# A new order of all engines in a software-pipelined loop, and an output product in two parts

**Trace summary.** One profiled execution on the slowest core, in us unless ns is written; L12 is line 12 of the kernel. 1 busy time (PEld: TensorE's weight loads), 2 busy tenths in 40 slices (PEclk: granted clock), 3 DMA queues, 4 the chain that ended last, 5 costly groups with the idle time before them and its releaser, 6 DMA issues. The chain is left out here.

```text
span 1286.8 us, 31616 instructions
## 1 busy us (share of the span) xinstructions
PE 1137.5 (88%) x9277; PEld 722.8 (56%) x9282; DVE 1083.6 (84%) x2514; ACT 952.8 (74%) x1809; POOL 844.5 (66%) x1663
## 2 busy tenths in 40 slices
PE   5799999999999999999999999999999977557620
PEld 4556666666666666666666666666666643321100
DVE  4888888898989899989898989899989974868874
ACT  4657888888888888888888888888888763524772
POOL 3125776676777776767777777676767655434566
PEclk9999999999999999999999999999999987665555
DMA  4112223222222222222222222222222114759998
GB/s 143 34 38 104 105 105 106 104 103 103 103 103 103 103 103 103 103 103 103 103 103 103 103 103 103 103 103 103 103 103 103 72 72 159 305 199 351 413 419 330
DMA packets 63476, 174.90 MB, mean 136 GB/s; under 512 B 11260, under 2 KB 22468, under 8 KB 63431
## 3 DMA queue, kind: packets, MB, share of 16 engines
q1 hardware_dynamic: 52118, 149.33, 31.2%
q10 hardware_dynamic: 5808, 23.07, 4.4%
q0 software_dynamic: 5504, 1.94, 1.1%
HBM read 69.06 MB, written 101.04 MB: 132 GB/s over the span
## 5 line engine op out<-in xcount | busy, mean ns | idle before, releaser
L1068 DVE SCALAR_TENSOR_TENSOR acc<-xT_all,cw_sb,acc 128x256 f32<-128x256 f32 x768 | 352.1, 518 | 6.4 <-ACT acc L767 6.3
L793 ACT ACTIVATE sg<-TS,bet,gam 128x256 f16<-128x256 f32 x256 | 129.8, 558 | 39.7 <-PE TS L466 20.7
L1401 POOL TENSOR_TENSOR AT<-AT,Wm 128x128 f32<-128x128 f32 x224 | 114.9, 513 | 40.3 <-DVE AT L1094 24.5
L486 PE MATMUL PR<-xT_all,w_sb 128*128 128x256 f32 x512 | 138.6, 395 | 2.7 <-ACT xT_all L731 2.7
L498 PE MATMUL WKB<-w_sb,tS 128*128 128x512 f32 x256 | 137.4, 618 | 0.0
L767 ACT ACTIVATE acc<-xT_all,cb_sb,cw_sb 128x256 f32<-128x256 f32 x256 | 132.8, 594 | 5.3 <-DVE xT_all L1054 3.4
L540 PE MATMUL OB<-th_all,AT 128*128 128x512 f32 x256 | 124.6, 610 | 12.9 <-POOL AT L1401 11.3
L568 PE MATMUL PR<-shT,w_mg_sb 128*64 128x128 f32 x2048 | 128.0, 279 | 6.5 <-ACT shT L776 6.5
L568 PE MATMUL PR<-shT,w_rk_sb 128*64 128x128 f32 x2048 | 125.9, 276 | 0.0
L568 PEld LDWEIGHTS PR<-shT,w_rk_sb 128*64 128x64 f32 x2048 | 110.5, 137 | 25.7 <-issue 25.7
L568 PEld LDWEIGHTS PR<-shT,w_mg_sb 128*64 128x64 f32 x2048 | 112.7, 139 | 18.8 <-issue 12.4
(11 more groups left out here) (266 smaller groups left out, 2773.2 us busy)
## 6 DMA issues: line engine op xcount, KB each, us to landing
xin_all<-in_x SPq DMA_DIRECT2D x32, 1024.0 KB
y_ring<-y_all SPq DMA_DIRECT2D x32, 1024.0 KB, 4.1
y_scratch<-y_all SPq DMA_DIRECT2D x32, 1024.0 KB, 6.1
own<-y_scratch SPq DMA_DIRECT2D x5, 2048.0 KB, 17.4
rows<-y_scratch SPq DMA_DIRECT2D x4, 2048.0 KB
out<-rows ACTq DMA_DIRECT2D x4, 2048.0 KB, 17.4
out<-own ACTq DMA_DIRECT2D x3, 2048.0 KB, 20.5
RX<-RE SPq DMA_DIRECT2D x128, 32.2 KB
```

The source lines that it names most:

```text
L486: i = pe.matmul(PR[:, 0:T], w0_sb[:, blk, :], xT[b][:, blk, HIST:HIST + T], start=(blk == 0), stop=(blk == NB - 1))
L793: nc.scalar.activation(sg[:, blk, :], TX[:, (blk % 2) * T:(blk % 2 + 1) * T], ACT.Sign, scale=gam[:, blk:blk + 1], bias=bet[:, blk:blk + 1 ...
L1068: v.scalar_tensor_tensor(acc[:, blk, :], xT[b][:, blk, i:i + T], cw_sb[:, blk, i:i + 1], acc[:, blk, :], ALU.mult, ALU.add).then_inc(e_con ...
L1401: q.tensor_tensor(late, late, Wm[:, :, l, :].rearrange("p c (n h) -> p c n h", h=h), ALU.add)\
```

**Starting point.**

- measured time: 1287.27 us (1285.68 to 1287.84)
- profiled execution, its own time: 1288.54 us
- its span: 1286.8 us, mean granted clock of TensorE 0.919
- TensorE matmul busy: 1137.5 us (88%)
- VectorE busy: 1083.6 us (84%)
- ScalarE busy: 952.8 us (74%)
- GpSimd busy: 844.5 us (66%)

**Task.**

```python
shift = silu(causal_depthwise_conv(x, conv_w, conv_b))      # 4 taps
rk = shift @ in_proj_w.T ; r, k = rk[..., :64], rk[..., 64:]
u = sigmoid(x @ w0.T @ w1.T + b1) * x
mg = shift @ mem_gate_w.T + mem_gate_b
sel, tau = softplus(mg[..., :64]), sigmoid(mg[..., 64:])
k = k / max(norm(k), 1e-12) * sel ** tau
S[t] = exp(-sel * tau)[:, None] * S[t-1] + k[:, None] * u[None, :]
o[t] = SCALE * r @ S[t]
x = layernorm(x + o + shift * residual_weight)
...
# feed-forward, tile by tile
cluster = argmax(sign(xf) @ cluster_sigs.T); tile = argmax over its 8 tiles
...
x = layernorm(x + (x + out))
```

**Change tried.** Each engine's `step` lists the same operations in another order, with some of them moved to a neighbouring step (`of(2)` in place of `of(3)` and the like); ScalarE's pipeline has three stages in place of four, GpSimd's three in place of two. TensorE's `output` becomes `out_products` (AT products and residual transposes) and `out_reads` (reads of the state). For chunk 0 the products come first, for chunk 1 the reads; the end of chunk 1's reads has an event of its own, `e_r1`, for which VectorE's writes of S and of the decay column wait in place of the whole output. The lines with `ends(...)`, which bear on the first and last steps alone, and the middle of ScalarE's and VectorE's lists are left out below.

```diff
-                    if isinstance(g, int) and g - 3 == NG - 1:
+                        store(*of(3))
+                    if live(g, 2):
+                        spread(*of(2))
+                    if isinstance(g, int) and g - 2 == NG - 1:
                         first_rows()
-                    if live(g, 3):
-                        store(*of(3))
 
...
-                def output(c, k, b):
+                def out_products(c, k, b):
 
                     done(pe, e_res[1], k)
+                    done(pe, e_AT, k)
+                    wait(pe, e_u[c], k)
+                    for h in range(2):
+                        pe.matmul(OB[:, half_cols(h)], AT[:, c, :], th[b][c][:, half_cols(h)], start=(c == 0), stop=False)
+                    for blk in range(NB):
+                        i = pe.matmul(OB[:, blk * P:(blk + 1) * P], zT[b][:, blk, chunk_cols(c)], ident[:],
+                                      is_transpose=True, start=False, stop=(c == 1 and blk % 4 == 3))
+                    if c == 1:
+                        i.then_inc(e_o[c].sem, 1)
+
+                def out_reads(c, k, b):
+
                     pe.wait_ge(d_rx, (k + 1) * 64)
                     if c == 0:
                         earlier(pe, e_S[1], k, 1)
                     else:
                         wait(pe, e_S[0], k)
-                    done(pe, e_AT, k)
-                    wait(pe, e_u[c], k)
-                    for h in range(2):
-                        pe.matmul(OB[:, half_cols(h)], AT[:, c, :], th[b][c][:, half_cols(h)], start=True, stop=False)
                     for h in range(2):
                         rows = chunk_rows(h)
-                        pe.matmul(OB[:, half_cols(h)], RX[rows, c, 0:CH], S[c][rows, :], start=False, stop=False)
-                    for blk in range(NB):
-                        i = pe.matmul(OB[:, blk * P:(blk + 1) * P], zT[b][:, blk, chunk_cols(c)], ident[:],
-                                      is_transpose=True, start=False, stop=(blk % 4 == 3))
-                    i.then_inc(e_o[c].sem, 1)
+                        i = pe.matmul(OB[:, half_cols(h)], RX[rows, c, 0:CH], S[c][rows, :], start=(c == 1), stop=(c == 0))
+                    i.then_inc(e_o[c].sem if c == 0 else e_r1.sem, 1)
 
...
+                    if live(g, 3):
+                        after(e_at0[1], g - 4)
+                        scores(*of(3))
+                    if live(g, 1):
+                        after(e_xev[1], g - 1)
+                        fill(2, *of(1))
+                    if live(g, 2):
+                        after(e_th[2], g - 2)
+                        squares_sum(*of(2))
+                    if live(g, 3):
+                        after(e_th[3], g - 2)
+                        k_turned(*of(3))
                     if live(g, 1):
                         after(e_xs, g - 2)
                         after(e_kk, g - 2)
                         after(e_rr, g - 2)
                         t_blocks(0, *of(1))
-                        after(e_km, g - 5)
+                        after(e_xev[2], g - 1)
                         fill(3, *of(1))
                         t_blocks(1, *of(1))
                     if live(g, 3):
                         t_blocks(2, *of(1))
                     if live(g, 4):
                         after(e_xev[3], g - 1)
                         y_turned(0, *of(4))
-                    if live(g, 1):
-                        t_blocks(3, *of(1))
                     if live(g, 3):
                         after(e_keTe, g - 3)
                         states(1, *of(3))
-                    if live(g, 0):
+                    if live(g, 1):
+                        t_blocks(3, *of(1))
+                    if live(g, 4):
                         after(e_sg[0], g - 4)
-                        fill(0, *of(0))
-                    if live(g, 1):
-                        after(e_tev, g - 1)
-                        projection(w_mg_sb, 2, 0, *of(1), opens=True)
-                    if live(g, 0):
-                        after(e_xev[0], g)
-                        fill(1, *of(0))
-                    if live(g, 1):
-                        after(e_S[0], g - 3)
-                        gate_product(0, *of(1))
-                    if live(g, 4):
-                        after(e_xev[1], g)
                         y_turned(1, *of(4))
                     if live(g, 3):
                         after(e_y[1], g - 4)
-                        output(0, *of(3))
-                    if live(g, 0):
+                        out_products(0, *of(3))
+                    if live(g, 4):
                         after(e_sg[1], g - 4)
-                        fill(2, *of(0))
-                    if live(g, 1):
-                        projection(w_rk_sb, 0, 0, *of(1))
+                        y_turned(2, *of(4))
+                    if live(g, 3):
+                        out_reads(0, *of(3))
+                    if live(g, 1):
+                        after(e_S[0], g - 3)
+                        gate_product(0, *of(1))
                     if live(g, 4):
-                        after(e_xev[2], g)
-                        y_turned(2, *of(4))
+                        after(e_sg[2], g - 4)
+                        y_turned(3, *of(4))
                     if live(g, 1):
                         after(e_S[1], g - 3)
                         gate_product(1, *of(1))
                     if live(g, 3):
                         after(e_y[0], g - 3)
-                        output(1, *of(3))
-                    if live(g, 4):
-                        after(e_sg[2], g - 4)
-                        y_turned(3, *of(4))
-                    if live(g, 1):
-                        projection(w_mg_sb, 2, 1, *of(1))
-                        after(e_th[0], g - 1)
-                        gate_product(2, *of(1))
-                        projection(w_rk_sb, 0, 1, *of(1), closes=True)
+                        out_reads(1, *of(3))
                     if live(g, 4):
                         after(e_sg[3], g - 4)
                         keys(*of(4))
-                    if live(g, 1):
+                    if live(g, 3):
+                        out_products(1, *of(3))
+                    if live(g, 0):
+                        after(e_km, g - 4)
+                        fill(0, *of(0))
+                    if live(g, 1):
+                        after(e_th[0], g - 1)
+                        gate_product(2, *of(1))
+                        after(e_tev, g - 1)
+                        projection(w_mg_sb, 2, 0, *of(1), opens=True)
+                        projection(w_rk_sb, 0, 0, *of(1))
                         after(e_th[1], g - 1)
                         gate_product(3, *of(1))
-                    if live(g, 2):
-                        after(e_at0[1], g - 3)
-                        scores(*of(2))
-                    if live(g, 1):
-                        after(e_th[2], g - 1)
-                        squares_sum(*of(1))
-                    if live(g, 2):
-                        after(e_th[3], g - 1)
-                        k_turned(*of(2))
+                    if live(g, 0):
+                        after(e_xev[0], g)
+                        fill(1, *of(0))
+                    if live(g, 1):
+                        projection(w_mg_sb, 2, 1, *of(1))
+                        projection(w_rk_sb, 0, 1, *of(1), closes=True)
 
...
-                    if live(g, 1):
-                        tap0(1, *of(1))
+                    tables(SILU_AND_TANH)
+                    if live(g, 1):
+                        tanh(0, *of(1))
+                        silu(0, *of(1))
                     if live(g, 0):
                         x_out(0, *of(0))
-                    if live(g, 2):
-                        tau_exp(*of(2))
+                    if live(g, 3):
+                        y_out(1, *of(3))
+                    if live(g, 1):
+                        tanh(1, *of(1))
+                    if live(g, 3):
+                        squares(0, *of(3))
+                    if live(g, 1):
+                        silu(1, *of(1))
+                    if live(g, 3):
+                        squares(1, *of(3))
+                    if live(g, 1):
+                        tanh(2, *of(1))
...
+                        tau_exp(*of(1))
+                        sel_log(*of(1))
+                    if live(g, 3):
+                        signs(1, *of(3))
                     if live(g, 0):
                         t_out(*of(0))
-
-                pipeline(act, step, 4)
+                        tap0(1, *of(0))
+                    if live(g, 3):
+                        signs(2, *of(3))
+                    if live(g, 1):
+                        decay_exp(*of(1))
+                    if live(g, 2):
+                        y_out(0, *of(2))
+                    if live(g, 3):
+                        signs(3, *of(3))
+                    if live(g, 1):
+                        key_scale(*of(1))
+                        level_exp(*of(1))
+
```

(165 more changed lines are left out.)

60 lines of the change are left out of this document (10 added, 50 removed).

**Forecast.** The prediction took TensorE to bound the loop, at 32.38 us a group. Its terms, 6 us from the steady state and 2 us from filling and draining, gave 1287.3 - 6 - 2 = 1279 us, range 1262 to 1293.

**Outcome.** Run time went down by 1.5%.

The kernel after takes 1265.86 us (median of four runs, 1264.65 to 1270.35) against 1286.47 us for the kernel before in the same comparison: ratio 0.9846, 95% interval 0.9819 to 0.9873, 20.6 us less. The forecast was 1279 us, and its range reached down to 1262: the direction and the range held, but the gain was two and a half times the 8 us forecast. The profiled execution of after took 1270.35 us, somewhat more than its three others (1264.65 to 1266.43).

The account below looks back on a forecast made before the run.

Parts of the forecast that it names:

- TensorE bounds the loop: Steady loop: TensorE busy 128.00 us of 128, VectorE 116.74; block starts say the same, one group costing 32.38 us.
- the term for TensorE: Steady loop: 0.4 us a group saved, 0.2 us given back, 32 x 0.2 = 6 us gained.
- by better filled waits: TensorE in steady state: 0.4 us a group saved, out of 0.3 us shown waits and part of the small hand-offs.
- the divided output: TensorE's output split: two added hand-offs a group, estimated 0.1 us more at each, 0.2 us given back.
- The waits on other engines: TensorE's longest-standing wait on another engine: 2.6 us over 8 groups, 0.3 us a group, counted as gainable.
- small hand-offs between blocks: Between TensorE's blocks, hidden by modelled ends: part of them gainable, within the 0.4 us a group saved.
- Filling and draining: Pipeline's two ends: some 2 us gained, as a group's first transposes and last keys lie closer together in the step.
- The way to the slower side: VectorE's waits line up with TensorE's, which stalls 0.3 us a group more: 1297 us; chance of slower 0.30.

**Why the prediction had the right direction and too small a size.**

**The main cause.** The change makes TensorE, which bounds the loop and whose matmuls hardly ever wait in it, faster by 0.70 us in each group: 31.68 in place of 32.38 us. It does so by laying projections next to each other and next to the scores, which leaves six runs of half-array matmuls (weights of 64 columns or 64 rows) among the full-array ones, where there were nine, and 13 changes of shape where there were 18. Two joined projections take 3.64 us, two apart 3.80, and each full-array neighbour that no longer borders on a half-array block is 0.05 to 0.10 us shorter. With the pairs of the new kernel taken apart again and every other engine left as it is, the period went up by 0.65 us to 32.33, without a wait in the rows of TensorE's matmuls, and the kernel took 1292.19 us, the whole gain lost.

**That TensorE bounds the loop was right.** It was read off starts that leave no room between blocks, and the trace after shows the same: 128.00 us busy of 128, and the same 2.6 us of waits in 256 us. These 2.6 us are waits of the weight loader; the matmuls show none there, so that even the 0.3 us a group which the prediction read from them was no time to be gained.

**The failing step** was the size of the term for TensorE: 0.4 us a group saved "by better filled waits", less 0.2 us for the divided output. It measured 0.70. The waits on other engines, 0.3 us a group, were not what was saved; they are still there. The prediction named small hand-offs between blocks, but took all of them for alike, did not see that their size depends on the shape of the neighbours, and did not count them in the two lists. Rows that show this were in the trace of before: the gate product takes 0.86 us between full-array blocks and 0.96 behind a projection. Block by block, the new period differs from the old by -0.32 us for the projections, -0.15 for the transposes of the input, -0.22 for the products and transposes of the output, -0.10 for the sum of squares and +0.07 for the rest, -0.72 in all, which is the measured -0.70 but for rounding. This says where the time went; as a forecast it was not to be had whole, since two joined projections and products without reads behind them stand only in the trace of after.

**The divided output** was charged 0.2 us a group and costs 0.03 to 0.04: with it alone the kernel before took 1288.24 us. In the new order its parts stand by themselves, one of the reads directly ahead of the keys, and its products and transposes are 0.22 us a group shorter, since they no longer surround a half-array block, while the blocks around the reads pay for it.

**Filling and draining** were put at 2 us gained. The first key comes 20.0 us earlier, but the last three groups take 20.8 us longer and the second stage 1.5 us, so that 2 us are lost. The prediction had no sum for either end, and that two changes of 20 us nearly cancel is luck. Both go with the new lists as a whole: the new kernel with its pairs taken apart has its first key at 120.1 us and needs 98.2 us for the last three groups, against 134 to 145 and 75.4 to 78.9 us in the five kernels tried on the old lists. Which engine's list it is was not tested.

**The way to the slower side** was that the other engines' lists hold TensorE up. The new lists do not, but it is what happens to a good order of TensorE in the old ones: with both pairs of projections joined in the kernel before, borders fell as intended and the kernel took 1351.05 us, with waits that fit one chain: ScalarE, GpSimd's statistics and VectorE's reading of a PSUM bank late one after the other. With only the last pair joined it took 1285.64 us, 0.2% less than before, with 0.2 of 0.35 us a group returned as waits. So the new order of the other engines is needed, though it saves next to nothing by itself: with it, and with the pairs apart, the period is 32.33 us against 32.38 before. It lets TensorE's cheaper order run unheld. The new lists of the other engines with TensorE's old list unchanged were not run.

**What to carry to other kernels.**

When TensorE is busy all the time and waits for nothing, list its blocks with the distances between their starts and look for the same block at two prices; the difference is what its neighbours cost. Then count the changes of shape in each order. Here a change less was worth some 0.14 to 0.19 us, both sides of the border together: 0.70 us for five, 0.65 for four, 0.35 for two, 0.19 for one. Join such blocks only with the other engines' lists in hand: joining both pairs in the old lists, one of whose blocks moved some 6 us ahead, made the kernel 64 us slower, where 14 to 17 us were to be saved. A difference in the time of the first result says little about the whole, as the draining can give it back.

**What the runs showed of the hardware that was not expected.**

- A change between full-array (128\*128) and half-array matmuls costs the full-array block 0.06 to 0.10 us, at its end or its start: the gate product takes 0.96 us behind a projection and 0.86 behind transposes, its bias part 0.31 ahead of a projection and 0.22 ahead of transposes, four transposes 0.50 behind a half-array block, 0.53 ahead of one and 0.44 between full-array blocks. A higher price alone is no proof of a change of shape: behind the keys, which are full-array in float16, the gate product takes 0.94 us as well. A projection itself takes 1.80 us when another follows it directly, 1.85 as the second of a pair and 1.90 alone.
- From projections with 64 columns straight to scores with 64 rows the price is not nothing either: the projection ahead takes 1.85 us, as it does ahead of a gate product, and the weights of the scores are not loaded ahead of their matmul.
- With waits in TensorE's stream the granted clock did not hold throughout. In the kernel before with both pairs joined it was 0.83 in one stretch of 20 us, part of it therefore at 1.2 in place of 2.4 GHz, after stretches with 1.62 and 0.69 us of 20 idle; the kernels before and after have 1.00 from 200 to 900 us. What set it off is not shown: the stretches from 400 to 440 us idled 1.78 and 1.47 us and kept 1.00. Two windows of that kernel:

```profile
460.00:480.00 20.00, 19.31 (x157) 12.19 (x157) 18.35 (x43) 15.75 (x31) 16.21 (x35) 1.00 0.03 7
480.00:500.00 20.00, 18.90 (x152) 13.74 (x150) 14.88 (x35) 13.69 (x31) 15.44 (x21) 0.83 0.45 166
```

The period there was 35.5 us in place of 34.8, so it explains little of the loss.
